# A four-layer graph network: edges laid on 128 partitions, update and products in overlapped groups, one more bf16 product per pair

### What is the reference?

```python
# layer 0: messages by a small network, summed, then an update network
h = relu(concat(x[src], edge_attr) @ W1 + b1)
agg = segment_sum(h @ W2 + b2, dst)
out0 = relu(concat(x, agg) @ U1 + c1) @ U2 + c2
# layer 1: graph convolution, symmetric degree norm, then elu, batch norm, layer norm
msg = (x @ W)[row] * (dinv[row] * w * dinv[col])[:, None]
out1 = norms(elu(segment_sum(msg, col) + b))
# layer 2: three hops with relations
msg = x[tail] * relation[etype];  x = l2_normalize(segment_sum(msg, head) / count);  res += x
# layer 3: attention over the edges, 8 heads of 16
scores = (q[dst] * k[src]).sum(-1) / 4;  w = segment_softmax(scores, dst)
out3 = segment_sum(v[src] * w, dst) @ out_w.T + out_b
```

### What does the change do?

Six things at once. Edges lie on 128 partitions, 415 on each, with a 416th column for the 5 edges left; its empty places are sent to spare rows behind the table. The first 64 columns' slots are computed ahead of the others. `update0` and `product` work in groups of 4 windows (3 where the width is 384) with two buffers for everything, without the copies of picked rows; the split of the queries into three bf16 parts is shared with ScalarE. In layer 0 each pair is followed by one more product of bf16 ones with 512 columns whose result nobody reads. At the end of `scores` most of each scan is done two turns earlier, and ScalarE does half of the copies. The clearing of the sums before `attend` moves to GpSimd.

```diff
-    EJ = E // WN
+    EL = E // P
+    REST = E - EL * P
+    EJ = EL + 1
...
-    dst_rows = nc.dram_tensor("dst_rows", (P * T, ROW), F32, kind="Internal").ap()
+    all_rows = nc.dram_tensor("dst_rows", (P * T + P, ROW), F32, kind="Internal").ap()
+    dst_rows = all_rows[0:P * T]
...
-            RING = 17
-            HALF = [(0, 9), (9, 8)]
+            RING = 16
+            HALF = [(0, 8), (8, 8)]
+            FIRST = 4
...
-                                    out=dst_rows, in_=rowbuf[:, j, :], in_offset=None,
+                                    out=all_rows, in_=rowbuf[:, j, :], in_offset=None,
                                     out_offset=bass.IndirectOffsetOnAxis(ap=placebuf[:, j:j + 1], axis=0)
                                 ).then_inc(scattered[h], 16)
...
-                        for w in range(NW):
-                            last = v.scalar_tensor_tensor(out=cumw[:, w, :], in0=cumw[:, w, :], scalar=off[:, w:w + 1],
-                                                          in1=onehot[:, w, :], op0=ALU.add, op1=ALU.mult)
-                        link(last)
-                        link(v.tensor_reduce(acc_place, cumw.rearrange("p w j -> p j w"), AX.X, ALU.add))
+                        for j in ((slice(0, FIRST * RING), slice(FIRST * RING, EJ)) if k == 0 else (slice(0, EJ),)):
+                            for w in range(NW):
+                                last = v.scalar_tensor_tensor(out=cumw[:, w, j], in0=cumw[:, w, j], scalar=off[:, w:w + 1],
+                                                              in1=onehot[:, w, j], op0=ALU.add, op1=ALU.mult)
+                            link(last)
+                            link(v.tensor_reduce(acc_place[:, j], cumw[:, :, j].rearrange("p w j -> p j w"), AX.X, ALU.add))
...
-        def product(title, source, weight, width, prepare, prepare_root, finish, store, after=None):
+        def product(title, source, weight, width, prepare, prepare_root, finish, store, split=None):
+            each = 4 if width <= D else 3
+            groups = [(w, min(each, NW - w)) for w in range(0, NW, each)]
...
                     def _(pe):
-                        pe.sem_inc(turned, 1)
-                        pe.sem_inc(mixed, 1)
-                        with pe.Fori(0, NW // BATCH) as g:
-                            pe.wait_ge(picked, g + 1)
-                            for i in range(BATCH):
-                                last = nc.tensor.transpose(bank(0, D, WN, i * 256), st[:, i, :], ident[0:WN, 0:WN])
-                            last.then_inc(turned, 1)
-                            pe.wait_ge(turned_out, g + 1)
-                            pe.wait_ge(finished, g + 1)
-                            for i in range(BATCH):
-                                o = bank(3, WN, width, i * stride)
-                                last = nc.tensor.matmul(o, hT[:, i, :], weight, start=True, stop=True)
-                            last.then_inc(mixed, 1)
+                        pe.wait_ge(ready, 1)
+                        for i in range(len(groups) + 1):
+                            if i < len(groups):
+                                w, n = groups[i]
+                                free_after(pe, turned_out, i)
+                                for k in range(n):
+                                    last = nc.tensor.transpose(bank(i % 2, D, WN, k * WN), source[:, w + k, :], ident[0:WN, 0:WN])
+                                last.then_inc(turned, 1)
+                            if i >= 1:
+                                m = i - 1
+                                n = groups[m][1]
+                                pe.wait_ge(turned_out, m + 1)
+                                free_after(pe, finished, m)
+                                o = rows_at(m)
+                                for k in range(n):
+                                    last = nc.tensor.matmul(o[:, k, :], hT[:, m % 2, k * WN:(k + 1) * WN], weight, start=True, stop=True)
+                                last.then_inc(mixed, 1)
...
+                    steady = sb("steady", [P, 512], BF16)
...
                             last.then_inc(mixed, 1)
+                            if kind == "mlp":
+                                nc.tensor.matmul(bank(6, P, 512), ones_b[:, :], steady[:, :], start=True, stop=True)
...
+                        if kind == "attend":
+                            pool.memset(acc[:, :, :], 0.0).then_inc(cleared, 1)
...
+                        def scan_early(g, p):
+                            if not isinstance(g, int) or g != TURNS - 2 or p >= HEADS:
+                                return
+                            dve.wait_ge(kept, EARLY // G + 2)
+                            v.tensor_tensor_scan(cand[:, p, 0:EARLY], window_reset[:, 0:EARLY], cand[:, p, 0:EARLY], 0.0, ALU.add,
+                                                 ALU.max).then_inc(scanned_early, 1)
...
                             for h in range(HEADS):
-                                greatest(v.tensor_tensor_scan(cand[:, h, :], window_reset[:, :], cand[:, h, :], 0.0, ALU.add, ALU.max))
+                                v.tensor_tensor_scan(cand[:, h, EARLY - 1:T], late_reset[:, :], cand[:, h, EARLY - 1:T], 0.0, ALU.add,
+                                                     ALU.max).then_inc(scanned_late, 1)
...
         with stage("update0") as (sb, sem):
+            FOUR = 4
+            quads = [(w, min(FOUR, NW - w)) for w in range(0, NW, FOUR)]
...
+                    pe.wait_ge(counted, 1)
+                    nc.tensor.transpose(COUNTS, counts[:, :], ident[0:WN, 0:WN]).then_inc(counts_turned, 1)
+                    for i in range(len(quads) + 2):
+                        if i < len(quads):
+                            turn_rows(i)
+                        if 1 <= i <= len(quads):
+                            mix_rows(i - 1)
+                        if i >= 2:
+                            mix_back(i - 2)
```

More of the change, by code:

```diff
@@ L40, in program @@
     NQ = T // PART
-    assert N == NW * WN and E == EJ * WN and D == 128 and A == 64 and NW % 5 == 0
-    dst_rows = nc.dram_tensor("dst_rows", (P * T, ROW), F32, kind="Internal").ap()
+    assert N == NW * WN and 0 < REST < P and D == 128 and A == 64 and NW % 5 == 0
+    all_rows = nc.dram_tensor("dst_rows", (P * T + P, ROW), F32, kind="Internal").ap()
+    dst_rows = all_rows[0:P * T]
     win_tab = nc.dram_tensor("win_tab", (2, T), I32, kind="Internal").ap()
@@ L239, in _, with load @@
                 def _(sp):
-                    sp.wait_ge(zero_ready, 1)
-                    for i, a in enumerate((dst, src, etype)):
-                        move(sp, keys[:, i, :], a.rearrange("(p j) -> p j", p=WN), loaded)
-                    move(sp, wts[:, :], eweight.rearrange("(p j) -> p j", p=WN), loaded)
+                    sp.wait_ge(zero_ready, 3)
+                    at = attr[0:P * EL].rearrange("(p j) a -> p j a", p=P)
+                    def load(c):
+                        for h, (lo, n) in enumerate(HALF):
+                            if not isinstance(c, int) or c > 0:
+                                sp.wait_ge(scattered[h], c * (16 * n))
+                            rest = isinstance(c, int) and c * RING + lo + n == EJ
+                            n = n - 1 if rest else n
+                            sp.dma_start(rowbuf[:, lo:lo + n, 0:A], at[:, bass.ds(c * RING + lo, n), :]).then_inc(attr_in[h], 16)
+                            if rest:
+                                sp.dma_start(rowbuf[0:REST, lo + n, 0:A], attr[P * EL:E]).then_inc(attr_in[h], 16)
+                    for i, a in enumerate((dst, src, etype)):
+                        sp.dma_start(keys[:, i, 0:EL], a[0:P * EL].rearrange("(p j) -> p j", p=P)).then_inc(loaded, 16)
+                        sp.dma_start(keys[0:REST, i, EL:EJ], a[P * EL:E].unsqueeze(1)).then_inc(loaded, 16)
+                    sp.dma_start(wts[:, 0:EL], eweight[0:P * EL].rearrange("(p j) -> p j", p=P)).then_inc(loaded, 16)
+                    sp.dma_start(wts[0:REST, EL:EJ], eweight[P * EL:E].unsqueeze(1)).then_inc(loaded, 16)
+                    load(0)
                     z = zeros[:, :].unsqueeze(1).broadcast_to([P, T // ZT, ZT * ROW])
@@ L257, in _ @@
                         sp.dma_start(o, a).then_inc(weights_in, 16)
[L259 to L267, removed]
+                    with sp.Fori(1, CHUNKS - 1) as c:
                         load(c)
+                    load(CHUNKS - 1)
                     sp.wait_ge(line_made, 1)
@@ L314, in send @@
                             pool.sem_inc(staged_seen, 1)
-                            pool.wait_ge(attr_in[h], c * 32 + 32)
+                            rest = isinstance(c, int) and c * RING + lo + n == EJ
+                            pool.wait_ge(attr_in[h], c * 16 + (32 if rest else 16))
                             pool.sem_inc(staged_seen, 1)
@@ L342, in put @@
                             act.copy(placebuf[:, lo:lo + n], place[:, 0, j]).then_inc(staged, 1)
-                    put(0)
```

(184 more changed lines are left out.)

204 lines of the change are left out of this document (93 added, 111 removed).

### Where does the old version spend its time?

How to read it: one execution, slowest core, us unless ns; L and a number is a source line. 1 busy time by engine, 2 the same in 40 slices (tenths; PEclk the granted TensorE clock), 3 DMA queues, 4 the chain that set the end, 5 groups by cost and what they waited for, 6 DMA issues and landing times. The chain is left out here.

```text
span 4736.8 us, 126897 instructions
## 1 busy us (share of the span) xinstructions
PE 3528.4 (74%) x30677; PEld 2901.4 (61%) x30678; DVE 3409.0 (72%) x11442; ACT 1313.8 (28%) x6395; POOL 3036.5 (64%) x3323
## 2 busy tenths in 40 slices
PE   0477104999995888854999699978999378886676
PEld 0011003777764555544999699978999267775675
DVE  9999303444443777769999799989999667766666
ACT  0000002333322444422222332223222122221564
POOL 2877774766641777743777577766777177774554
PEclk9999655555556555557999799989999655555788
DMA  6222222333330222231111211122111255555332
GB/s 174 42 44 44 47 44 57 78 74 74 73 40 22 53 53 52 53 44 38 52 52 52 49 52 52 52 44 58 52 52 53 46 155 155 154 153 104 91 97 70
DMA packets 317082, 325.55 MB, mean 69 GB/s; under 512 B 122274, under 2 KB 264525, under 8 KB 316887
## 3 DMA queue, kind: packets, MB, share of 16 engines
q0 software_dynamic: 105584, 203.98, 19.1%
q1 hardware_dynamic: 211428, 120.77, 9.4%
HBM read 252.62 MB, written 71.43 MB: 68 GB/s over the span
## 5 line engine op out<-in xcount | busy, mean ns | idle before, releaser
L766 POOL DMA_INDIRECT hop_gbuf<-table,hop_slot x1122 | 1072.7, 956 | 509.1 <-issue 281.9
L766 POOL DMA_INDIRECT layer_gbuf<-table,layer_slot x880 | 830.1, 943 | 499.8 <-issue 241.9
L1206 DVE TENSOR_TENSOR acc<-PS,acc 125x129 f32 (+3 forms) x2640 | 652.1, 286 | 404.3 <-PE PS L1035 224.4
L962 PE MATMUL PS<-held,hop_nodes 125*128 125x128 bf16 x14850 | 929.0, 220 | 0.5 <-DVE hop_nodes L1144 0.5
L962 PEld LDWEIGHTS PS<-held,hop_nodes 125*128 125x128 bf16 x14850 | 881.5, 98 | 10.5 <-DVE hop_nodes L1144 1.7
L318 POOL DMA_INDIRECT dst_rows<-places_rowbuf,places_placebuf x425 | 518.0, 1219 | 217.8 <-issue 217.8
L766 POOL DMA_INDIRECT scores_gbuf<-tab_kv,scores_slot x440 | 429.1, 975 | 226.2 <-issue 125.5
L1035 PE MATMUL PS<-layer_hm,layer_S 128*125 128x130 f32 (+1 forms) x1760 | 532.4, 457 | 38.3 <-DVE acc L1206 27.4
L852 ACT COPY hop_lt<-PS 96x256 bf16<-96x256 bf16 x660 | 242.8, 368 | 1017.5 <-PE PS L979 966.0
L1035 PE MATMUL PS<-hop_hm,hop_S 128*125 128x129 f32 x2640 | 451.0, 295 | 58.1 <-DVE acc L1206 50.7
L1144 DVE TENSOR_SCALAR hop_nodes<-lines,node_id 125x384 bf16 (+1 forms) x1650 | 474.8, 340 | 8.6 <-issue 5.0
(11 more groups left out here) (351 smaller groups left out, 6498.3 us busy)
## 6 DMA issues: line engine op xcount, KB each, us to landing
edge_v<-scores_gbuf SPq DMA_DIRECT2D x220, 128.0 KB, 2.6
attend_gbuf<-edge_v SPq DMA_DIRECT2D x220, 128.0 KB
hop_gbuf<-table,hop_slot POOLq DMA_INDIRECT x1122
dst_rows<-places_zeros SPq DMA_DIRECT2D x1, 14960.0 KB, 46.7
layer_rows<-dst_rows SPq DMA_DIRECT2D x220, 68.0 KB, 1.9
layer_gbuf<-table,layer_slot POOLq DMA_INDIRECT x880
scores_gbuf<-tab_kv,scores_slot POOLq DMA_INDIRECT x440
dst_rows<-places_rowbuf,places_placebuf POOLq DMA_INDIRECT x425, 2.9
```

Source lines behind the costliest of these rows:

```text
L766: pool.indirect_dma_start(out=gbuf[:, p, k, :], out_offset=None, in_=table, in_offset=bass.IndirectOffsetOnAxis(ap=slot[:, p, k:k + 1], ax ...
L962: last = nc.tensor.matmul(local_at[:, b * P:(b + 1) * P], nodes[:, p, i, b * P:(b + 1) * P], held3[:, w0 + i, c, :], start=False, stop=(w0 ...
L1206: v.tensor_tensor(a, summed_at(p, WIDTH)[:, k, :], a, ALU.add).then_inc(added, 1)
```

### What were the times without the change?

| stretch (us) | stage in it | PE busy | PE clock | DVE busy | GpSimd instructions |
|---|---|---|---|---|---|
| 560 to 640 | places, scatters alone | 0 of 80 | 0.50 | 0 of 80 | 54 |
| 960 to 1040 | layer 0 | 80.00 of 80 | 0.50 | 39.01 | 59 |
| 1680 to 1760 | layer 1 | 66.20 of 80 | 0.50 | 57.46 | 65 |
| 2240 to 2320 | first hop | 78.42 of 80 | 1.00 | 76.80 | 64 |
| 4160 to 4240 | scores | 66.26 of 80 | 0.50 | 55.91 | 62 |
| 4560 to 4640 | attend | 64.76 of 80 | 0.84 | 55.42 | 119 |

### What was expected?

Bounds: GpSimd issuing scatters, TensorE at half clock in layer 0, one batch's chain in update0 and products. Terms -27-115-30-30-19-40 sum to -261 us; predicted 4,485 us, range 4,430 to 4,630.

### Did it help?

Run time went down by 4.9%.

The kernel takes 4509.31 us (median of four runs, 4507.81 to 4514.2) against 4742.99 us for the kernel before beside it: a ratio of 0.9509, with an interval from 0.9493 to 0.9526. The profiled execution took 4514.2 us, its span is 4512.5 us.

| stage | before (us) | after (us) | difference |
|---|---|---|---|
| places | 742.2 | 641.4 | -100.8 |
| first product | 38.5 | 31.1 | -7.4 |
| layer 0 | 608.5 | 569.4 | -39.1 |
| update0 | 90.5 | 43.3 | -47.2 |
| second product | 38.0 | 32.1 | -5.9 |

The account below looks back on a forecast made before the run.

Parts of the forecast that it names:

- Scatters: In the placing of edges: 128 even rows make each scatter cost 1.25 us, 416 for 520 us instead of 647, roughly -115 us.
- Earlier start: Before the first scatter: slicing the first placement cuts 14.39 and 19.00 us to about 7, -27 us.
- Layer 0: Added product raises the clock (chance 0.65), so gathers bind, -40 us; without the rise +95 us.
- Update0: In update0: it becomes bound by its matmuls, about 55 us of 87, -30 us.
- Products: In the products: they lose their picks and the splitting of queries, together -30 us.
- the end of `scores`: Scans and the picks behind them shrink from 24 to about 8 us; with the memset moved away, -19 us.

### Why was the prediction nearly right, and which terms were mis-sized?

The forecast was 4,485 us, with a range from 4,430 to 4,630; measured were 4509.31. Its terms added up to -261 us, the two traces show -224.3 between them.

**The main cause.** No single change made the 4.9%, but the largest part is the length of GpSimd's scatters: with 128 rows one takes 967 ns in the median, with 125 rows 1187 ns. With the scatters put back to 125 rows, and so the edges of three partitions left out, the kernel took 4579.15 us, 70 us more, and the stage `places` 78.2 us more. With 112 rows a scatter took 945 ns. Behind it come the regrouped update (-47.2 us), layer 0 (-39.1 us) and the four regrouped products (-37.4 us together). Update and products were not put back one by one: their figures are differences between the traces before and after.

**Scatters, forecast -115 us.** The mechanism was right: that the cost lies in the 125 rows was guessed from the shorter gathers of 128 rows, and the runs with 125 and 112 rows bear it out. The size was off. The forecast took 1.25 us from one scatter to the next; over the whole run it is 552.8 us for 415 steps, 1.33 us. From first to last start the scattering shrank from 646.0 to 552.8 us, by 93 us. The median cost 0.97 us plus 0.30 us of gap, but the mean was 1.017 us, since some scatters took longer while VectorE worked, one of them 10.95 us.

**Earlier start, forecast -27 us.** The slots of the first 64 columns were to be ready early and the scatters to start with them. This step failed: the first scatter moved from 91.75 to 80.08 us only, 11.7 us. The forecast looked at VectorE's chain alone, which did get 27 us shorter, and not at the engine between it and the scatter: ScalarE staged the slots behind its copies of the weights, for which it waited until 76 us. The trace of the kernel before shows these copies too, in front of the staging (start, us, engine, line):

```profile
76.65 0.25 ACT L333 COPY b2U<-PS 1x128 f32<-1x128 f32 x1
...
90.14 0.22 ACT L341 COPY places_rowbuf<-places_meta 125x36 f32<-125x36 f32 x1 [13.25 <-DVEq L471]
```

So without moving the staging the scatters could not start before about 77 us. With the staging put ahead of the copies, scatters started at 64.54 us. Even then half of the 15.5 us was lost, as one scatter stood for 9.11 us while VectorE ran 25 operations on the slots of the other columns.

**Layer 0, forecast -40 us with a chance of 0.65 that the added product raises the clock.** It came in, -39.1 us. The granted clock rose from 0.50 to 0.74 over the stage, and the wait moved from TensorE, busy for 68.53 of 80 us instead of all 80, to the gathers (65 instead of 59 in 80 us), as forecast. Without the added product, layer 0 took 608.9 us at 0.50 and the kernel 4551.84 us, 42.5 us more. The forecast argued from a stretch of the attention that mixes f32 and bf16 products and was granted 0.84, against layer 1, granted 0.50 in spite of its bf16 products. It chose the right one, but as a guess between two rows, and it misread one: TensorE is busy there for 64.49 of 80 us, which is 81% and not 65%. Why layer 1 stays at 0.50 is open.

**Update0, forecast -30 us.** It gave -47.2 us. That the overlapped groups would be bound by their matmuls came close (TensorE is busy for 35.48 of the stage's 43.3 us), but these were put at about 55 us, of 87 for the five batches, which in the trace end at 1478.9 us and so took 85. Before, TensorE was busy for 68.48 us; now it is for 35.48, with 143 matmuls instead of 275 and a granted clock of 0.88 instead of 0.59. How much is the clock and how much the fewer matmuls was not tried apart; as an estimate from these figures, the clock alone takes 68.48 us to about 46 (times 0.59 over 0.88). It isn't owed to the product added in layer 0: without that the stage took 44.0 us, at a clock of about 0.89.

**Products, forecast -30 us, and the end of `scores`, forecast -19 us.** The four products (without the picking copies, in overlapped groups) gave -37.4 us, `scores` and `attend` -17.2 us: sized about right.

**What the sum left out.** Layer 1 and the hops, whose code is the same, took 17.4 us longer, 13.0 of them in the hops. The forecast had no term for stages that weren't touched. With scatters of 125 rows the hops took 1522.6 us instead of 1536.9, as before the change; layer 1 stayed long, at 678.5 us.

Together: places 41 us less than forecast (start and scatters), 17 us given back in untouched stages, 17 and 7 us more from update and products, and about 3 us of small differences make the 37 us between the sum and the traces.

### What carries over to other kernels?

When an indirect DMA's cost matters, count its rows: here 128 and 112 rows were quick and 125 were 23% slower, and comparing it with a DMA of another row count in the same trace was enough to suspect it. An earlier result saves only what the next engine's program order lets through: look at what stands ahead of the consumer on every engine between. A product that nobody reads can pay for itself where TensorE runs full at half clock, as in layer 0, the one stage where it was tried; in update0 overlapped groups of wider products raised the clock without one.

### What was not expected of the hardware?

**A scatter on GpSimd can stand still while VectorE works.** In the kernel after one scatter lasts 10.95 us, next to others of 0.97 us:

```profile
135.26 1.39 POOL L333 DMA_INDIRECT dst_rows<-places_rowbuf,places_placebuf  x1 [0.30 <-issue]
136.95 10.95 POOL L333 DMA_INDIRECT dst_rows<-places_rowbuf,places_placebuf  x1 [0.30 <-DMA places_rowbuf<-in_edge_attr_dram]
148.20 0.97 POOL L333 DMA_INDIRECT dst_rows<-places_rowbuf,places_placebuf  x1 [0.30 <-issue]
...
132.90 14.15 DVE L483 SCALAR_TENSOR_TENSOR places_cum<-places_cum,places_small,places_onehot 128x416 f32<-128x416 f32 x25
147.09 17.53 DVE L486 TENSOR_REDUCE H<-places_cum 128x416 f32<-128x10400 f32 x1
```

It ends at 147.90 us, right after VectorE's 25 operations with two inputs and a column of scalars (until 147.05 us), while the 17.53 us of summing that follow, with one input, leave scatters at 0.97 us. The Trainium skill, in "SBUF — State Buffer", section "SBUF: two separate sides", says that VectorE and GpSimd share a pair of ports that one of them holds for a whole instruction, VectorE with two inputs in SBUF among the cases, against a GpSimd operation that reads SBUF. The trace agrees in part. The long scatter ends with the operations that have two inputs; but it lasted through many of them, of about 0.57 us each (14.15 us by 25), not one, and the scatter ahead of it, begun in the same operations, took only 1.39 us. One input is no safeguard either: in the kernel with 112 rows one scatter lasted 3.73 us, until 106.03 us, beside 25 comparisons with one input that ran until 105.92 us. Why some scatters stand and others don't is open. It isn't new with the change: the kernel before has one scatter of 11.14 us.

**After scatters of 128 rows the unchanged hops took longer than after scatters of 125.** The hops go by the second order of the edges and do not read the table that the scatters fill. With 128 rows per scatter the three hops took 1536.9 us (1536.2 without the added product, 1536.6 with the staging first). With 125 rows per scatter, and no other edit, they took 1522.6 us, as before the change (1523.9). The gathers in the hops go along with it. Their group in the kernel after (busy, mean ns, idle before):

```profile
L830 POOL DMA_INDIRECT hop_gbuf<-table,hop_slot x1122 | 1083.4, 966 | 511.6 <-issue 302.6 <-ACT hop_slot L902 209.0
```

and in the kernel that scatters 125 rows:

```profile
L830 POOL DMA_INDIRECT hop_gbuf<-table,hop_slot x1122 | 1071.5, 955 | 509.9 <-issue 280.7 <-ACT hop_slot L902 229.2
```

A gather is 11 ns longer, which makes 11.9 us of busy time, and the idle time grows by 1.7 us. With 112 rows per scatter the hops lie between, at 1530.3 us with 960 ns a gather, so it isn't simply quick scatters against slow ones. How the rows of a scatter reach the gathers of a later stage stays open.
